# Pair products of a recommendation tower: four samples on 128 columns of the array, or twice two samples on 64

### What does this kernel compute?

```python
e = jnp.stack([tbl_0[ids[:, 0]], ..., tbl_25[ids[:, 25]]], axis=1)        # 2048 x 26 x 128
combined = jnp.concatenate([dense_features[:, None, :], e], axis=1)       # 2048 x 27 x 128
interactions = jnp.einsum('bnd,bmd->bnm', combined, combined)
z = jnp.concatenate([dense_features, interactions[:, _TRIU_I, _TRIU_J]], axis=1)
h = jnp.concatenate([z, dense_features], axis=1)
h = jnp.maximum(h @ W_top1 + b_top1, 0.0)      # 607 -> 512
h = jnp.maximum(h @ W_top2 + b_top2, 0.0)      # 512 -> 256
y = h @ W_top3                                 # 256 -> 1
```

### What does the change do?

Each quad is now multiplied by two matmuls instead of one: the first two samples on columns 0 to 63 of the array, the other two on columns 64 to 127, each against the 52 moving columns of its own two samples. The results of a quad take 52 columns of a bank where they took 104, so a bank holds eight quads, a tile takes four banks instead of eight, and each of the four copies of a bank moves 208 elements on 32 partitions instead of 104. VectorE's other work that stood beside banks (one-hot matrices, the transposes of the products) and the transposes of rows are moved to the same places in terms of the new banks.

```diff
+HALF = QUAD // 2
+BANK_QUADS = 8
+QBANKS = TILE // QUAD // BANK_QUADS
+TURNS_AFTER = [range(0, 1), range(1, 2), range(2, 3), range(3, TGROUPS)]
-QBANKS = TILE // QUAD // 4
-TURN_BESIDE = 10
+TURN_BESIDE = 5
-ONE_HOT_BESIDE = [2, 3, 4, 6, 7, 8, 9]
+ONE_HOT_BESIDE = {1: range(0, 3), 2: range(3, 4), 3: range(4, 5), 4: range(5, 7)}
-EARLY_FIRST, EARLY_BESIDE = range(5), {2: [5], 3: [6], 7: [7], 8: range(8, 14)}
+EARLY_FIRST, EARLY_BESIDE = range(5), {1: [5, 6], 3: [7], 4: range(8, 14)}
...
-            g = s * (TILE // QUAD) + 4 * r
+            g = s * (TILE // QUAD) + BANK_QUADS * r
             for j in range(QUAD):
                 part = slice(j * SLOT, (j + 1) * SLOT)
-                src = gram_ring[r % 4][part, 0:4 * QUAD * (NODES - 1)].rearrange("p (w i m) -> p i m w", w=4, i=QUAD)[:, j, :, :]
-                ev = copy(products[part, :, g:g + 4], src)
+                src = gram_ring[r % 4][part, 0:BANK_QUADS * HALF * (NODES - 1)].rearrange(
+                    "p (w i m) -> p i m w", w=BANK_QUADS, i=HALF)[:, j % HALF, :, :]
+                ev = copy(products[part, :, g:g + BANK_QUADS], src)
...
-                for w in range(4):
-                    c = s * TILE + (4 * r + w) * QUAD
-                    mm = nc.tensor.matmul(gram_ring[r % 4][:, w * QUAD * (NODES - 1):(w + 1) * QUAD * (NODES - 1)],
-                                          features[:, c:c + QUAD, :], features[:, c:c + QUAD, PAD:SLOT - 1],
-                                          start=True, stop=True)
+                for w in range(BANK_QUADS):
+                    for half in range(2):
+                        c = s * TILE + (BANK_QUADS * r + w) * QUAD + half * HALF
+                        mm = nc.tensor.matmul(gram_ring[r % 4][half * HALF * SLOT:(half + 1) * HALF * SLOT,
+                                                               w * HALF * (NODES - 1):(w + 1) * HALF * (NODES - 1)],
+                                              features[:, c:c + HALF, :], features[:, c:c + HALF, PAD:SLOT - 1],
+                                              start=True, stop=True)
```

More of the change, by code:

```diff
@@ L216, in build @@
         used_by = [sum(v <= u for v, _ in granules) for u in range(NO)]
-        assert NGRAN % ONE_HOT_SLOTS == 0 and len(ONE_HOT_BESIDE) == ONE_HOT_SLOTS
+        assert NGRAN % ONE_HOT_SLOTS == 0 and sum(map(len, ONE_HOT_BESIDE.values())) == ONE_HOT_SLOTS
+        assert sum(map(len, TURNS_AFTER)) == TGROUPS
         def load_tail(engine, u):
@@ L254, in for_tiles @@
                 multiply(0, r)
-                if r < TGROUPS and not late:
-                    turn(1, r)
+                if not late:
+                    for q in TURNS_AFTER[r]:
+                        turn(1, q)
             between()
@@ L676, in multiply @@
                             make_one_hot(1, g, False)
-                    if beside in ONE_HOT_BESIDE and not first and not last:
-                        make_one_hot(group + 1, ONE_HOT_BESIDE.index(beside), False)
+                    if not first and not last:
+                        for g in ONE_HOT_BESIDE.get(beside, []):
+                            make_one_hot(group + 1, g, False)
                     if beside == TURN_BESIDE:
```

### What does the profiler show before the change?

How to read it: one execution, slowest core, us unless ns; L and a number is a source line. 1 busy time by engine, 2 the same in 40 slices (tenths; PEclk the granted TensorE clock), 3 DMA queues, 4 the chain that set the end, 5 groups by cost and what they waited for, 6 DMA issues and landing times.

```text
span 431.5 us, 8423 instructions
## 1 busy us (share of the span) xinstructions
PE 372.4 (86%) x2688; PEld 344.1 (80%) x2688; DVE 243.9 (57%) x1011; ACT 209.2 (48%) x609; POOL 297.7 (69%) x344
## 2 busy tenths in 40 slices
PE   0775987997958999998989999998989988999887
PEld 0765987876857998897978988897989888898765
DVE  4996568008592049930979059911996069911360
ACT  2442626345632377443843377434843466435732
POOL 4777777777777777777777777777777777774000
PEclk9996998999897999999999999999999999999989
DMA  7995242122233223232323323322223212121000
GB/s 204 257 261 163 72 100 54 51 66 69 71 70 84 65 55 90 68 88 61 81 67 87 78 55 85 76 84 56 78 65 98 67 50 55 51 56 37 2 0 0
DMA packets 20842, 34.27 MB, mean 79 GB/s; under 512 B 6261, under 2 KB 14333, under 8 KB 20807
## 3 DMA queue, kind: packets, MB, share of 16 engines
q0 software_dynamic: 9728, 19.94, 18.3%
q1 hardware_dynamic: 10882, 13.68, 11.9%
q10 hardware_dynamic: 196, 0.24, 0.3%
HBM read 33.82 MB, written 0.01 MB: 78 GB/s over the span
## 4 chain that ended last, share of the span: by engine, by line
POOL 64%; issue 20%; PE 11%; DMA 2%; ACT 1%; DVE 1%; POOLq 0%
POOL rows L364 62%; PE gram_ps L426 2%; PE lookup_ps L391 2%; DMA index<-in_ids_cols 1%; PE mlp_ps L426 1%; PE mlp_ps L452 1%; POOL carrier L362 1%; ACT work L247 1%; DVE work L644 1%; PE rows_ps L405 1%; PE mlp_ps L458 1%; PE lookup_ps L505 1%; PE mlp_ps L505 1%; POOL index_now L359 1%; PE rows_ps L512 1%
## 5 line engine op out<-in xcount | busy, mean ns | idle before, releaser
L364 POOL DMA_INDIRECT rows<-in_tbl,index_now x304 | 289.2, 951 | 90.1 <-issue 87.9
L621 DVE TENSOR_SCALAR one_hot<-ids_all,row_number 125x256 fp32r<-125x256 int32 x448 | 139.0, 385 | 12.1 <-DMA ids_all<-in_ids_rows 6.6
L391 PE MATMUL lookup_ps<-one_hot,part_hi 125*128 125x256 f32 x448 | 118.7, 302 | 18.0 <-DVE part_lo L601 10.5
L391 PE MATMUL lookup_ps<-one_hot,part_lo 125*128 125x256 f32 x448 | 112.9, 290 | 0.0
L391 PEld LDWEIGHTS lookup_ps<-one_hot,part_hi 125*128 125x128 f32 x448 | 89.4, 200 | 19.2 <-issue 15.9
L391 PEld LDWEIGHTS lookup_ps<-one_hot,part_lo 125*128 125x128 f32 x448 | 89.3, 199 | 0.5
L426 PE MATMUL gram_ps<-features 128*128 128x104 f32 x512 | 65.8, 276 | 8.5 <-DVE work L247 5.4
L247 ACT COPY work<-mlp_ps 32x104 f32<-32x104 f32 x256 | 60.4, 236 | 25.7 <-PE mlp_ps L426 22.2
L426 PEld LDWEIGHTS gram_ps<-features 128*128 128x128 f32 x512 | 60.8, 192 | 13.8 <-DVE work L247 6.2
L405 PE MATMUL rows_ps<-ident,rows 128*128 128x128 f32 x304 | 48.3, 293 | 26.2 <-DMA rows<-in_tbl,index_now 24.4
L652 DVE COPY y_row<-mlp_ps 1x256 f32<-1x256 f32 x7 | 4.3, 608 | 109.3 <-PE mlp_ps L463 109.3
(11 more groups left out here) (50 smaller groups left out, 171.9 us busy)
## 6 DMA issues: line engine op xcount, KB each, us to landing
ids_all<-in_ids_rows SPq DMA_DIRECT2D x49, 128.0 KB, 3.1
rows<-in_tbl,index_now POOLq DMA_INDIRECT x304
rows<-in_tbl SPq DMA_DIRECT2D x4, 448.0 KB
work<-in_tbl SPq DMA_DIRECT2D x3, 448.0 KB
dense_t<-in_dense_cols SPq DMA_DIRECT2D x8, 128.0 KB, 2.3
ids_all<-in_ids_rows SPq DMA_DIRECT2D x1, 768.0 KB, 8.9
w2s<-in_w SPq DMA_DIRECT2D x1, 512.0 KB
w1z<-in_w SPq DMA_DIRECT2D x2, 240.0 KB
```

Source lines behind the costliest of these rows:

```text
L364: nc.gpsimd.indirect_dma_start(rows[:, slot, i, :], None, tables[f], bass.IndirectOffsetOnAxis(ap=index_now[:, slot, i:i + 1], axis=0),).t ...
L391: mm = nc.tensor.matmul(out, table[:, c, :], one_hot[:, g % ONE_HOT_SLOTS, c - part[0], :], start=(c == 0 and table is part_hi[u]), stop=( ...
L621: ins = nc.vector.tensor_scalar(one_hot[:, g % ONE_HOT_SLOTS, c - part[0], :], ids_all[0:ROWS, u, :], row_number[0:ROWS, kind, c:c + 1], N ...
```

### What were the times without the change?

| | |
|---|---|
| time, median of 3 runs | 432.77 us (430.7 to 433.9) |
| span of the profiled execution | 431.5 us |
| TensorE matmul busy | 372.4 us (86%), 2688 instructions |
| TensorE weight load busy | 344.1 us (80%), 2688 instructions |
| VectorE busy | 243.9 us (57%), 1011 instructions |
| ScalarE busy | 209.2 us (48%), 609 instructions |
| GpSimd busy | 297.7 us (69%), 344 instructions |
| products (L426): matmul busy | 65.8 + 63.0 us, 1024 records |
| copies of the products (L247) | ScalarE 60.4 + 30.2 us, VectorE 33.5 us |

### What was predicted before the run?

The prediction took GpSimd's serial gathers to set the pace, with TensorE almost as busy, so only the tail could gain: 2.5 + 2.5 + 0.7, near 5.5 us, giving 427.5 us, range 421 to 434.

### Faster or slower?

The edit cost 3.1% of the run time.

| | before | after |
|---|---|---|
| time, median | 432.23 us (430.7 to 433.9) | 446.06 us (441.4 to 447.21) |
| ratio after / before | | 1.0307, 95% interval 1.0246 to 1.0368 |
| span of the profiled execution | 431.5 us | 445.4 us |
| mean granted clock of TensorE | 0.972 | 0.893 |
| TensorE matmul busy | 372.4 us | 334.4 us |

Slower by 3%, although TensorE, ScalarE and VectorE all have less to do. The last two rows split the loss: the last gather ends 16.9 us later, the tail behind it is 3.0 us shorter, and 16.9 - 3.0 is the 13.9 us between the two spans. The ratios in this document leave out executions more than 1.5% above the fastest of the same kernel; medians and ranges hold all.

A forecast was written before the change was run, and what follows sets the result against it.

The forecast's parts named there:

- GpSimd "waits for nothing else, and is done near 394.5 us": Middle of the kernel: GpSimd issues 304 gathers one after another, 0.95 us each, unhindered, and ends near 394.5 us.
- A saving per group ahead of the last gather only lets TensorE wait for rows: Groups before the last gathers: what the change saves there gains no time; it pays only in the tail.
- The pair products of a tile cost 3.6 us at best where they cost 7.2, and 4.5 to 5 us are counted on: Tail matmuls: the array's halves running side by side cut a tile from 7.2 to 4.5 to 5 us, at best 3.6.
- The rival named in the prediction: Product matmuls: an 80 ns floor per record makes TensorE set the pace, about 455 us; chance 0.12 of slower by over 1%.
- 2 to 2.7 us off each pass: Tail's two passes of pair products: cheaper matmuls save 2 to 2.7 us in each, entered as 2.5 twice.
- The last copies take 1.3 us where eight took 2.0: ScalarE copies ending a pass: half as many, 310 ns each, take 1.3 us instead of 2.0; 0.7 in the sum.
- The sum: Tail behind the last gathers: 2.5 + 2.5 + 0.7, near 5.5 us saved, giving 427.5 us.

The follow-up runs named there:

- run 28: Changed kernel with all seven one-hot granules (28 VectorE instructions) beside bank 1 in one unbroken run; 465.62 us, ratio 1.0784.
- The kernel with the transposes: Changed kernel with four small transposes put between the copy of y and the run of 12 one-hot instructions; 431.38 us, ratio 0.9977.
- the kernel with none held in its trace: Changed kernel with the three one-hot granules beside bank 1 made beside bank 2, behind the first copy of products; 427.02 us, ratio 0.9878.

### Why was the prediction wrong?

**The cause of the outcome.** The change moved 12 VectorE instructions that make one-hot matrices from behind VectorE's first copies of products to right behind the copy of y, the result row of the group before. There they run without a gap for 3.20 us, and GpSimd, which issues the gathers and sets the pace, is kept from finishing one gather for that time, in six groups: 16.9 us. With those 12 instructions moved behind the copies again and all else of the change left in, the kernel took 427.0 us and its last gather ended at 395.2 us instead of 411.4; with only that placement put into the old kernel, it took 449.0 us. Why one gather is held there and not behind the copies stays open.

**GpSimd "waits for nothing else, and is done near 394.5 us".** This is the step that failed. It was true of the kernel before, and was carried over to the kernel after unchecked. GpSimd waits for no semaphore after either; it is held inside an instruction, where the chain of waits shows only a longer gather. The 394.5 us is the right end of the last gather before, although the digit 4 in the slice says that 4 tenths of it were busy and not that the work stopped there. The diff has lines that place VectorE's one-hot work anew, and the prediction priced none of them: VectorE was 57% busy and off the path, which says nothing of what it does to its neighbour. In the Trainium skill, the page "SBUF — State Buffer", section "Who interferes with whom", says that VectorE in certain modes and GpSimd exclude each other from a shared pair of SBUF ports, and that whoever issues first has it for the whole instruction. By that rule, as an estimate from the 0.267 us of one instruction, a gather would wait for one one-hot instruction, about 0.3 us, and six gathers would lose 2 us. The trace agrees that one blocks the other, and differs in length: 12 instructions in a row blocked a gather for 3 us, and with all the one-hot instructions of a group in one run 28 of them blocked it for 7 us. That ports are what they share is the page's reading; these runs show only the waiting. Whether these one-hot instructions run in such a mode no run here shows.

**A saving per group ahead of the last gather only lets TensorE wait for rows.** Right. The matmuls of the products went from 128.8 to 72.4 us busy, and TensorE's wait for gathered rows from 24.4 to 68.7 us.

**The pair products of a tile cost 3.6 us at best where they cost 7.2, and 4.5 to 5 us are counted on.** Better than counted, where the clock was full. The chain of waits after, in the tail (start, length, what):

```profile
412.29 2.00 PE gram_ps L433 x64
414.30 0.96 PE mlp_ps L433 x32
415.25 0.02 issue
415.28 0.32 ACT work L252
...
421.18 3.66 PE gram_ps L433 x64
424.84 1.73 PE mlp_ps L433 x32
426.57 0.02 issue
426.60 0.32 ACT work L252
```

In the first pass 64 records take 2.00 us, 31 ns each where one took 112 ns before, so a quad costs 124 ns instead of 224, and a tile about 4.0 us. The weight loads start in pairs, the second 6 or 7 ns behind the first and the next pair some 52 ns later, where before they started singly, 112 ns apart: two small records run side by side. The Trainium skill's page "TensorEngine Tiling (Array Packing)", section "Key Properties", says that tiles of the array load weights and multiply in parallel; the pairs agree, though the trace does not name the half that a record used. The rival named in the prediction, a floor of 80 ns a record that would have made the kernel take 455 us, did not appear.

**"2 to 2.7 us off each pass."** Right in the first pass, which took 5.7 us (412.29 to 417.98, with its copies) instead of 8.5. Wrong in the second, 8.13 us instead of 8.55. There 64 records took 3.66 us, 57 ns each. The windows of the products of both passes after give the granted clock (core 0: length, busy of each engine, then the clock, DMA share, GB/s):

```profile
412.30:417.00 4.70, 4.70 (x136) 4.59 (x136) 2.11 (x5) 2.94 (x10) 0.00 (x0) 1.00 0.03 9
421.20:427.00 5.80, 5.80 (x110) 5.80 (x110) 1.90 (x6) 1.68 (x6) 0.00 (x0) 0.50 0.01 3
```

The clock stood at the full level, 2.4 GHz, in the first and at the lower one, 1.2 GHz, in the second; between them TensorE had been idle for 1.4 us ahead of a transpose and for other short waits. Before, both passes ran at the full clock (1.00). Over the kernel the mean clock fell from 0.972 to 0.893, and it was 0.913 with the twelve instructions moved back, so the larger part of that fall came with the faster products: TensorE has less to do in the same time. The prediction left that out.

**"The last copies take 1.3 us where eight took 2.0."** The price of one was near (322 ns, estimated 310), the count was wrong: banks 2 and 3 both go to ScalarE, so eight copies stand at the end still, and they take 2.67 us instead of 1.98. The term has the other sign: a loss of 0.7 us in each of the two passes, where the sum had one gain of 0.7.

**The sum.** The tail behind the last gather became 3.0 us shorter, against 5.5 forecast. The first pass began 1.9 us later relative to the last gather (0.85 us after it instead of 1.05 us before it), the passes gave 2.8 and 0.4, and the layers behind them ran 1.7 us shorter (16.1 instead of 17.8), since before it was there that the clock fell (0.88 between 418 and 431 us). The 427.5 us forecast lies beside the 427.0 us of the kernel without the misplaced run. That is partly luck, as the parts differ from those of the sum: in that kernel's trace, of an execution of 432.0 us, the tail behind the last gather took 35.0 us, 2 us less than before and not 5.5.

### What carries over to other kernels?

Where GpSimd issues gathers one after another and sets the pace, look at which VectorE instructions run beside them, not only at how busy VectorE is: here an unbroken run of one-hot instructions stopped a gather for all its length, up to 7 us, and other instructions directly ahead of the run made it rarer (four transposes, 0.45 us) or stopped it (four copies of products, 1.5 us). When a change renumbers the slots that other work is hung on, list that work and compare its order on each engine before and after; here one line of placement outweighed the matmuls. And if the mean of an instruction that depends on nothing has grown by some per cent, look for a few long ones before believing that all grew.

### What did the runs show of the hardware that was not expected?

- 12 or 28 VectorE tensor_scalar instructions (125 x 256, int32 to fp32r) at 0.267 us each held one gather of GpSimd for 2.0 to 3.2 or 6.8 to 7.3 us. In runs that took 0.30 to 0.32 us an instruction (12 in 3.6 to 3.9 us, 28 in 8.4 to 8.9 us) the same instructions let every gather through at 0.94 to 1.04 us.
- Which of the two happens is not fixed by what stands ahead alone. Behind copies of products no gather was held in twelve groups of two executions. Directly behind the copy of y the gather was held in six of six groups in three profiled executions, in five of six in one, and in four of six with four copies of products ahead of that copy; with four transposes behind it, in two of six. In all three groups that the copy of y did not hold, the run began 0.77 to 0.79 us after a gather's start, and none of the 27 held ones began there, though one began 0.82 us after a gather's start; no run tested this. The kernel with the transposes took 425.8 to 438.4 us, and one held gather costs some 2.7 us, but only one execution has a trace, and the kernel with none held in its trace took 425.4 to 432.0 us, so how much of the spread comes from held gathers is not shown.
- Matmuls on 64 columns each, by turns on either half of the array, ran at 31 ns a record of 64 weight columns and 52 moving columns with the clock at 1.00 and at 57 ns with it at 0.50, against 112 ns for 128 and 104 at 1.00. Their weight loads started in pairs 6 or 7 ns apart.
